# The two norm values of a row stored side by side, its DMA and readers changed, and one softmax unit moved behind xn1

## The edit

The DRAM tensor norm_rows and its copy norm_row are laid out with mean and inverse deviation of a node next to each other. inverse_root writes the deviation over the variance in mean_var, and rstd is gone, so one DMA of 16 bytes for each partition takes the place of two DMAs of single elements. Readers of norm_row step over it with a stride of four elements, and do so graph by graph: centre and scale_h0 have two instructions where they had one. In the first step normalise(g, 4) of VectorE moves behind norm_apply(1, ...), which writes xn1.

```diff
-    norm_rows = nc.dram_tensor("norm_rows", [2, PAIR, P], F32)
+    norm_rows = nc.dram_tensor("norm_rows", [P, PAIR, 2], F32)
...
-        rstd = sb("rstd", [P, 2, PAIR])
-        norm_row = sb("norm_row", [P, 2, PAIR, P])
+        norm_row = sb("norm_row", [P, P, PAIR, 2])
...
+        def row_of(w, b):
+            return norm_row[:, :, b, w:w + 1].rearrange("p n w -> p w n").to_broadcast([P, C, P])
...
-                sp.dma_start(norm_rows[0].rearrange("b n -> n b"), mean_var[:, 0, :, 0],
-                             allow_slow_non_contiguous=True).then_inc(row_out, 16)
-                sp.dma_start(norm_rows[1].rearrange("b n -> n b"), rstd[:, 0],
-                             allow_slow_non_contiguous=True).then_inc(row_out, 16)
+                sp.dma_start(norm_rows[:], mean_var[:, 0]).then_inc(row_out, 16)
...
-                wait(sp, row_out, n, 32, -32)
+                wait(sp, row_out, n, 16, -16)
...
-                sp.dma_start(norm_row[:].rearrange("p w b n -> p (w b n)"),
-                             norm_rows.rearrange("(a w) b n -> a (w b n)", a=1).to_broadcast([P, 2 * PAIR * P])
+                sp.dma_start(norm_row[:].rearrange("p n b w -> p (n b w)"),
+                             norm_rows.rearrange("(a n) b w -> a (n b w)", a=1).to_broadcast([P, 2 * PAIR * P])
...
-                pool.tensor_tensor(rstd[:, which], var_eps[:, which], minus_half[:],
+                pool.tensor_tensor(mean_var[:, which, :, 1], var_eps[:, which], minus_half[:],
...
-                pool.tensor_tensor(xT_sb[:].rearrange("p c b n -> p c (b n)"),
-                                   xT_sb[:].rearrange("p c b n -> p c (b n)"),
-                                   norm_row[:, 0:1].rearrange("p w b n -> p w (b n)").to_broadcast([P, C, PAIR * P]),
-                                   ALU.subtract).then_inc(xT_centred, 1)
+                for b in range(PAIR):
+                    last = pool.tensor_tensor(xT_sb[:, :, b], xT_sb[:, :, b], row_of(0, b), ALU.subtract)
+                last.then_inc(xT_centred, 1)
...
-                                            rstd[:, which, b:b + 1],
+                                            mean_var[:, which, b, 1:2],
...
-                nc.vector.scalar_tensor_tensor(
-                    hT0[:].rearrange("p c b n -> p c (b n)"), xT_sb[:].rearrange("p c b n -> p c (b n)"), 0.0,
-                    norm_row[:, 1:2].rearrange("p w b n -> p w (b n)").to_broadcast([P, C, PAIR * P]),
-                    ALU.max, ALU.mult).then_inc(hT0_ready, 1)
+                for b in range(PAIR):
+                    last = nc.vector.scalar_tensor_tensor(hT0[:, :, b], xT_sb[:, :, b], 0.0, row_of(1, b),
+                                                          ALU.max, ALU.mult)
+                last.then_inc(hT0_ready, 1)
...
                 mask_scores(g, parity, 6)
                 if not prev:
 
-                    normalise(g, 4)
                     residual0(n, 1 - parity, 1)
                     row_max(g, 6)
...
                     norm_apply(1, n, xs[:, 1 - parity], xn1)
+                    normalise(g, 4)
                     normalise(g, 5)
```

## What the kernel has to compute

```
h = relu(layernorm(x))                               # 64 graphs, 128 nodes, 512 features
alpha = softmax(relu((h wq)(h wk)^T) * (adj != 0), axis=1)
x = x + alpha (h w)                                  # graph layer, "0"
h = relu(layernorm(x))
q, k, v = h Wq + bq, h Wk + bk, h Wv + bv            # 16 heads of 32
x = x + (softmax(mask(q k^T / sqrt(32), adj)) v) Wo + bo   # attention layer, "1"
```

## Baseline

| | |
|---|---|
| time, median of 3 | 1498.74 us (1498.33 to 1499.33) |
| profiled execution, its time | 1503.39 us |
| profiled execution, its span | 1501.2 us |
| TensorE (PE) busy | 1491.2 us, 99% |
| VectorE (DVE) busy | 1053.7 us, 70% |
| ScalarE (ACT) busy | 917.5 us, 61% |
| GpSimd (POOL) busy | 196.2 us, 13% |
| mean granted clock of TensorE | 0.999 |

### Profiler output for the unedited kernel

One profiled execution on the slowest core, in us unless ns is written; L12 is line 12 of the kernel. 1 busy time (PEld: TensorE's weight loads), 2 busy tenths in 40 slices (PEclk: granted clock), 3 DMA queues, 4 the chain that ended last, 5 costly groups with the idle time before them and its releaser, 6 DMA issues.

```text
span 1501.2 us, 35585 instructions
## 1 busy us (share of the span) xinstructions
PE 1491.2 (99%) x13060; PEld 1333.6 (89%) x13060; DVE 1053.7 (70%) x2228; ACT 917.5 (61%) x3152; POOL 196.2 (13%) x133
## 2 busy tenths in 40 slices
PE   9999999999999999999999999999999999999999
PEld 6899888999888998889988899988899888999888
DVE  6966677766786666767667766677766677666775
ACT  4655575565665655756556656556565566565566
POOL 0111111011111111110111101111101111011100
PEclk9999999999999999999999999999999999999999
DMA  7102121111211121211112111121111221112100
GB/s 245 52 28 57 49 56 42 38 39 49 56 42 42 35 56 49 56 42 35 42 49 56 42 42 35 50 55 45 45 40 44 49 56 42 42 35 49 28 15 29
DMA packets 65510, 73.51 MB, mean 49 GB/s; under 512 B 21200, under 2 KB 37840, under 8 KB 65488
## 3 DMA queue, kind: packets, MB, share of 16 engines
q1 hardware_dynamic: 63760, 72.95, 17.8%
q10 hardware_dynamic: 1728, 0.27, 0.1%
HBM read 56.37 MB, written 16.84 MB: 49 GB/s over the span
## 4 chain that ended last, share of the span: by engine, by line
PE 93%; DVE 2%; DMA 2%; issue 2%; ACT 0%; POOL 0%; SPq 0%; another core or an unknown queue 0%; DVEq 0%; POOLq 0%; ACTq 0%
PE banks L920 34%; PE banks L931 12%; PE banks L932 11%; PE banks L933 11%; PE banks L1105 7%; PE banks L1077 4%; PE banks L1116 4%; PE banks L1004 4%; PE banks L943 2%; PE banks L1020 1%; PE banks L1021 1%; PE banks L1022 1%; DMA norm_rows<-rstd 1%; DMA probs<-in_L_gnn_wk 1%; DMA norm_row<-norm_rows 0%
## 5 line engine op out<-in xcount | busy, mean ns | idle before, releaser
L466 ACT ACTIVATE probs<-probs,nmax 128x128 f32<-128x128 f32 x1024 | 397.5, 397 | 61.2 <-DVE nmax L712 61.0
L707 DVE SCALAR_TENSOR_TENSOR probs<-banks,mask_add 128x512 f32<-128x512 f32 x256 | 169.7, 684 | 166.2 <-PE banks L1116 164.7
L466 ACT ACTIVATION_READ_ACCUMULATOR probs<-probs,nmax 128x1 f32 x1024 | 200.5, 196 | 0.7 <-issue 0.6
L719 DVE TENSOR_TENSOR probs<-probs,rsums 128x512 f32<-128x512 f32 x256 | 179.4, 701 | 8.7
L712 DVE TENSOR_REDUCE nmax<-probs 128x4 f32<-128x512 f32 x256 | 171.1, 678 | 1.2
L473 ACT ACTIVATE probs<-banks 128x512 f32<-128x512 f32 x256 | 144.6, 593 | 31.7 <-PE banks L1105 31.6
L931 PE MATMUL banks<-hT_hi,wq_hi 128*128 128x256 f32 x512 | 149.6, 292 | 0.0
L1105 PE MATMUL banks<-ident,probs 128*128 128x128 f32 x1024 | 146.0, 276 | 0.3 <-DVE probs L719 0.2
L932 PE MATMUL banks<-hT_lo,wq_hi 128*128 128x256 f32 x512 | 143.5, 280 | 0.0
L933 PE MATMUL banks<-hT_hi,wq_lo 128*128 128x256 f32 x512 | 143.4, 280 | 0.0
L933 PE MATMUL banks<-hT_hi,wk_lo 128*128 128x256 f32 x512 | 143.3, 280 | 0.0
(11 more groups left out here) (130 smaller groups left out, 3765.0 us busy)
## 6 DMA issues: line engine op xcount, KB each, us to landing
x_in_sb<-in_x SPq DMA_DIRECT2D x32, 512.0 KB, 3.3
out_x<-xs SPq DMA_DIRECT2D x31, 512.0 KB, 4.5
xT_sb<-in_xT SPq DMA_DIRECT2D x30, 512.0 KB, 3.3
norm_row<-norm_rows SPq DMA_DIRECT2D x30, 256.0 KB, 5.5
adj_sb<-in_adj SPq DMA_DIRECT2D x32, 128.0 KB, 2.1
adjT_sb<-in_adjT SPq DMA_DIRECT2D x32, 128.0 KB, 2.4
probs<-in_L_gnn_wq SPq DMA_DIRECT2D x4, 256.0 KB, 6.1
probs<-in_L_gnn_wk SPq DMA_DIRECT2D x4, 256.0 KB, 6.7
```

The costliest lines, as they stand in the source:

```text
L466: last = nc.scalar.activation(probs[:, u, j], probs[:, u, j], ACT.Exp, bias=nmax[:, u, j:j + 1], accum_out=sums[:, u, j:j + 1])
L707: nc.vector.scalar_tensor_tensor(probs[:, u], banks[:, 0:HC, i * P:(i + 1) * P], SCALE, mask_b, ALU.mult, ALU.add).then_inc(score_masked, 1)
L719: nc.vector.tensor_tensor(probs[:, u], probs[:, u], rsums[:, u].rearrange("p (h a) -> p h a", a=1).to_broadcast([P, HC, P]), ALU.mult).the ...
```

## On the chip

Change in run time: +0.22%.

The changed kernel takes 1502.22 us (median, 1501.19 to 1502.81) against 1498.66 us for the kernel before: 1.0022 times as long, 95% interval 1.0014 to 1.0030. The forecast was 1495.2 us, between 1493.8 and 1499.2.

What follows compares the result with a forecast made beforehand. The prediction took TensorE to bound the kernel, so only its waits could be removed: 1498.7 us, less 4.2 for the first step's wait and slow clock, plus 0.7 for late units, gives 1495.2 us, range 1493.8 to 1499.2.

Steps and rivals of the forecast that it cites:

- The idle 2.5 us goes, and the slow clock with it: up to 4.2 us: First step, before the transposes of xn1: moving normalise(g, 4) behind xn1 ends TensorE's wait and low clock, saving up to 4.2 us.
- 0.7 us back for units that come late: First step: units 4 to 6 and the low half of h1 come late to their products, costing about 0.7 us.
- The norm row changes little: Middle steps: two strided halves cost perhaps 0.2 us more on GpSimd and 0.1 on VectorE, off the path.
- Strided reads double centre: Middle steps: centre takes 4.8 us, TensorE idles some 0.3 us in each of 30 steps, about 1504 us; slower given 0.08.

## Review

### Why the prediction was wrong

**The main cause was no term of it.** The prediction said that TensorE is busy for all of a middle step, so that only a wait can be taken away or added. It put the pace of the matmuls themselves at no change, without a reason, and that step failed. The change removed the tile rstd, which moved every tile behind it down by 32 bytes in each partition. With that, the 256-column matmuls that stream hT_hi and hT_lo start 118.9 ns apart in place of 117.4; a middle step, in which TensorE never idles, takes 46.01 us in place of 45.86, some 30 times: 4.5 us. The proof is a run of the changed kernel with one unused tile of 32 bytes in rstd's place, and nothing else altered: 1497.87 us in place of 1502.22. The change without the shift is thus not distinguishable from the kernel before (ratio 0.9995, 0.9986 to 1.0005), and the shift accounts for the whole slowdown. With only the tiles up to hT1_lo left shifted the kernel took 1500.87 us, so about two thirds of the 4.35 us come with those tiles. In that run the 256-column matmuls are as slow as in the change (17.48 and 17.47 us of a step, where all tiles back give 17.34); what came back is 0.04 us a step in the output projection, whose operand attT lies behind hT1_lo.

**"The idle 2.5 us goes, and the slow clock with it: up to 4.2 us": the mechanism was right, the size came from one execution.** The forecast took this from one unit of softmax (normalise(g, 4)) that waited under centre in the first step, and gave 0.7 us back for units that come late. The wait before the transposes of xn1 went away, by the trace after and by a run with only the call moved. But that run took 1498.37 us against 1498.47, worth nothing within 0.1%. So the term that was to bring 3.5 us net brought none. Without the shift of the tiles the kernel took 1497.87 us: inside the forecast range of 1493.8 to 1499.2, but as a kernel that gained nothing, and not by the forecast's sum.

The profiled execution of the kernel before was an unlucky one: centre began as unit 4 did, and held it for its full length (2.88 us in place of 0.69). With the same order of calls, in profiles of the kernel before with 32 and with 64 unused bytes, centre began 1.4 us ahead of unit 4, which then took 1.55 and 1.56 us; TensorE idled 1.24 and 1.18 us, and the clock stayed at 1.00. So the term to be had was about 1.2 us of waiting and no clock at all, and the units put off give it back: the transposes of units 5 and 6 then wait 0.15 and 0.16 us, and the second step's first score product starts at 87.07 us with the call moved and at 87.06 with the old order (and 64 unused bytes).

Centre was late in the profile before because the row was: 11.25 us passed there between the issue of the row's last write and that of its read, and 9.8 to 10.3 in three other profiles with the same DMAs. The hint was in the numbers at hand: the profiled execution took 1503.39 us where the timed ones took 1498.74, so 4.65 us of it were its own. Its irregular places come to about that much (a first step of 37.16 us against 34.67 with 64 unused bytes, and 2.1 and 0.7 us too many in two middle steps), so the long wait can hardly have been in the timed executions. No second profile of that very program was taken.

The Trainium skill says in "SBUF — State Buffer", section "Who interferes with whom", that a VectorE instruction with two SBUF inputs contends with a GpSimd instruction that reads SBUF, for a pair of ports that only one of them can hold. The traces agree: unit 4 (probs and rsums, both in SBUF) took 2.88 us when centre was just ahead of it, while residual0 with one input in PSUM kept its 0.69 us beside centre in a middle step.

**"The norm row changes little": right in the total, wrong in the parts.** The new norm row alone, at the old addresses and with unit 4 in front, took 1497.82 us (ratio 0.9993, 0.9984 to 1.0003). The two halves of centre take 1572 ns each on average, 3.1 us together where one instruction took 2.4; that is 0.7 us more, not 0.2. The two halves of scale_h0 take 2.11 us together, where it was 1.22: 0.9 us more, not 0.1. Neither is on the path: GpSimd still idles 2.0 to 2.1 us ahead of inverse_root in a middle step (medians of the four profiles with the new row). That the profile before shows only 0.82 us there (median 0.96) is again its own: three other profiles with the old row have medians of 2.2 to 2.3. The row's read tells the same: 5.5 us to landing in the profile before, 4.3 to 4.4 in the three others with the old row, 4.0 to 4.1 with the new one. What the new write gains, it gains in the first step; in the middle steps the read is issued behind the store of x, 9.75 us after the write (median), where the profiles with the old row have 9.3 to 9.7.

**"Strided reads double centre": this way to a slower kernel fell.** The forecast gave it about 1504 us. Centre went from 2.40 to 3.09 us and not to 4.8 (which from its start at 717.08 would have ended at 721.9, not 721.5), and TensorE got no new wait from it. The measured time came out on that side, 1502.22 us, for another reason, so its nearness to 1504 is chance.

What stays open is how an address changes the pace. Shifts of the tiles from xT_sb on by -32, 0, +32 and +64 bytes gave middle steps of 46.01, 45.86, 45.44 and 45.87 us, the whole kernel 1502.2, 1498.7, 1485.8 and 1498.5 us. A place within 64 bytes is refuted as the rule, since -32 and +32 share it. The -32 was only run with the new row, the other shifts with the old one; the changed kernel at the old addresses agrees with the kernel before, so the row should not matter. Whether it is the distance of the moving operand from the weights, which stayed where they were, or from other tiles between xT_sb and hT1_lo, was not tried. Nor is it only a matter of the moving operand (the one that streams through): in the product of w_lo and hT_hi that is w_lo, which stayed, while hT_hi moved, and its starts too went from 237.5 to 232.7 ns and to 227.5 ns with the shifts of -32 and +32.

### What to carry to other kernels

Where an engine is busy without a gap, look at its pace as well as at its waits: take the time over many steps of the same kind, divided by their number, and compare the mean of one instruction of the same form, before believing a story about engines that wait. A tile added or removed ahead of the operands of the busiest matmuls is a change of its own; keep the addresses (an unused tile in the place) when something else is to be judged, and try a few shifts, for here one of them was worth 12.6 us and the change itself nothing that could be measured. And where the profiled execution is slower than the timed ones, a wait that it shows once is to be counted with doubt.

### What the runs showed of the hardware

- The time between starts of back-to-back 256-column fp32r matmuls depends on where the operands lie in SBUF: for the same product (hT_lo by wk_hi) 118.9, 117.4 and 114.5 ns with the tiles 32 bytes down, in place and 32 bytes up. The 512-column product of w_lo by hT_hi has 232.7, 237.5 and 227.5 ns in the same three.
- Reading norm_row with a step of four elements made VectorE's scalar_tensor_tensor take 1.09 us for 512 elements a partition, where it took 1.22 us for 1024 with dense rows: 2.13 against 1.19 ns for an element. Stride and split weren't tried apart.
- One DMA of 16 bytes a partition lands in 1.4 us (median) and lets the read of the row be issued 2.34 us after it in the first step (56.52 - 54.18; 2.3 to 2.7 us in four profiles); with two DMAs of single elements it was 11.25 us (65.53 - 54.28; 9.8 to 11.3 us in four profiles).
